# Field-pair interactions of a recommender: PE-array tile shapes of the slots and of the sums

### What is the reference?

```python
e = stack([tbl_f[ids[:, f]] for f in range(32)], axis=1)      # 2048 x 32 x 64
rows, cols = triu_indices(32, k=1)                            # 496 pairs
p, q = e[:, rows, :], e[:, cols, :]
pij = einsum('bpe,dpe,bpd->bp', p, kernel, q)                 # 2048 x 496
z = pij @ W.T + b                                             # 2048 x 256
h = concatenate([z, dense_ctx], axis=1)                       # 2048 x 272
h = maximum(h @ W_top1 + b_top1, 0)
h = maximum(h @ W_top2 + b_top2, 0)
y = h @ W_top3
```

### Which lines change?

Each slot and each batch is issued as two matmuls on 64x128 tiles of the array instead of eight on 64x32 tiles (the look-up of the first chunk: one 64-column tile a field instead of two of 32 columns). Each quad is summed by four matmuls on 128x32 tiles instead of eight on 64x32: the selector has two columns, one for each half of the rows, so both pairs of a block land in neighbouring rows of one bank. A group is 16 quads in one bank, and the groups use two banks in turn. Quads are summed two at a time, three units after the last slot of the second. The batched pairs have a group of their own, so the join is four plain transposes instead of 32 accumulating tile matmuls. The dense inputs lie in group 2, are loaded by four DMAs instead of eight as soon as that group is copied out, and come last among the terms of the first layer, whose terms wait for their own group each.

```diff
-GROUP_QUADS = 32
-HALVES = 2
+GROUP_QUADS = 16
...
+PHASE = 2
+assert NQUADS % PHASE == 0 and GROUP_QUADS % PHASE == 0
+
 RING = 3
-SUM_LAG = 4
+SUM_LAG = 3
...
-BATCHED_AT = NQUADS - (NGROUPS - 1) * GROUP_QUADS
-BATCHED_ROWS = BATCHED // (HALVES * 4)
-SPARE_AT = BATCHED_AT + BATCHED_ROWS
+SPARE_AT = 2 * (NQUADS - (NGROUPS - 1) * GROUP_QUADS)
 SPARE = 32 - SPARE_AT
-assert HALVES * 4 * SPARE == DENSE and BATCHED_ROWS % BATCHED_FIELDS == 0
-
-
-NSUMS = NGROUPS * HALVES
+assert 4 * SPARE == DENSE and BATCHED == P
+
+
+NSUMS = NGROUPS + 1
+DENSE_GROUP = NGROUPS - 1
+SUM_TERMS = [g for g in range(NSUMS) if g != DENSE_GROUP] + [DENSE_GROUP]
...
 def batched_row(m, c):
 
-    half, n = divmod(((m - BATCHED_ROWS_OF[0]) * 2 + c) * BATCHED_FIELDS, 4 * BATCHED_ROWS)
-    return half, n // BATCHED_ROWS * 32 + BATCHED_AT + n % BATCHED_ROWS
+    return ((m - BATCHED_ROWS_OF[0]) * 2 + c) * BATCHED_FIELDS
 
 
 def sum_rows():
     rows = [0] * (NSUMS * P)
     for n in range(NBLOCKS):
-        quad = n // 4
+        group, pos = divmod(n // 4, GROUP_QUADS)
         for half, pair in enumerate(block_pairs(n)):
-            rows[(quad // GROUP_QUADS * HALVES + half) * P + n % 4 * 32 + quad % GROUP_QUADS] = pair_index(*pair)
+            rows[group * P + n % 4 * 32 + 2 * pos + half] = pair_index(*pair)
...
-            quads = [q for q in range(NQUADS) if last_slot_of_quad(q) == which]
-            sums += [(at + SUM_LAG, ("sum", i, q)) for q in quads]
+            for last in (q for q in range(PHASE - 1, NQUADS, PHASE) if last_slot_of_quad(q) == which):
+                sums += [(at + SUM_LAG, ("sum", i, q)) for q in range(last - PHASE + 1, last + 1)]
...
-                sp.wait_ge(s_sums_out, (i + 1) * NSUMS)
-                for b in range(8):
-                    row = 32 * (b % 4) + SPARE_AT
-                    sp.dma_start(sums_sb[row:row + SPARE, NSUMS - HALVES + b // 4, 0:cols(i)],
+                sp.wait_ge(s_sums_out, i * NSUMS + DENSE_GROUP + 1)
+                for b in range(4):
+                    row = 32 * b + SPARE_AT
+                    sp.dma_start(sums_sb[row:row + SPARE, DENSE_GROUP, 0:cols(i)],
                                  dense_t[b * SPARE:(b + 1) * SPARE, at:at + cols(i)]).then_inc(s_dense, 16)
...
             def group_out(i, g):
-                if g < NGROUPS - 1:
-                    act.wait_ge(s_summed, i * NQUADS + GROUP_QUADS * (g + 1))
+                if g < NGROUPS:
+                    act.wait_ge(s_summed, i * NQUADS + min(GROUP_QUADS * (g + 1), NQUADS))
                 else:
                     act.wait_ge(s_joined, i + 1)
 
                 wait(act, s_layer, i * NOUTS)
-                for half in range(HALVES):
-                    nc.scalar.activation(sums_sb[:, g * HALVES + half, 0:cols(i)], sums[:, half, 0:cols(i)],
-                                         ACT.Copy).then_inc(s_sums_out, 1)
+                nc.scalar.activation(sums_sb[:, g, 0:cols(i)], sums[:, g % 2, 0:cols(i)],
+                                     ACT.Copy).then_inc(s_sums_out, 1)
...
-                        for e in range(0, EMB, QUARTER):
-                            col = c * EMB + e
-                            last = nc.tensor.matmul(bilinear[col:col + QUARTER, bank, :],
-                                                    tables_sb[0:parts, f, k, e:e + QUARTER],
-                                                    one_hot[0:parts, n % ONE_HOT_RING * 2 + c, :],
-                                                    start=k == 0, stop=k == TABLE_STEPS - 1, tile_position=(0, col))
+                        last = nc.tensor.matmul(bilinear[c * EMB:(c + 1) * EMB, bank, :], tables_sb[0:parts, f, k, :],
+                                                one_hot[0:parts, n % ONE_HOT_RING * 2 + c, :],
+                                                start=k == 0, stop=k == TABLE_STEPS - 1, tile_position=(0, c * EMB))
                     last.then_inc(s_looked_up, 1)
...
                 for row, double in ((0, low), (EMB, m)):
-                    for col in range(0, P, QUARTER):
-                        last = nc.tensor.matmul(bilinear[col:col + QUARTER, bank + row // EMB, 0:n],
-                                                k_sb[row:row + EMB, operand, col:col + QUARTER],
-                                                emb_t[row:row + EMB, double, 0:n], start=True, stop=True,
-                                                tile_position=(row, col))
+                    last = nc.tensor.matmul(bilinear[:, bank + row // EMB, 0:n], k_sb[row:row + EMB, operand, :],
+                                            emb_t[row:row + EMB, double, 0:n], start=True, stop=True,
+                                            tile_position=(row, 0))
                 last.then_inc(s_bilinear, 1)
...
                 for row in (0, EMB):
-                    for col in range(0, P, QUARTER):
-                        last = nc.tensor.matmul(bilinear[col:col + QUARTER, bank + row // EMB, :],
-                                                emb_t[row:row + EMB, m, t * P + col:t * P + col + QUARTER],
-                                                k_sb[row:row + EMB, operand:operand + len(BATCH_DOUBLES), :],
-                                                start=True, stop=True, tile_position=(row, col))
+                    last = nc.tensor.matmul(bilinear[:, bank + row // EMB, :],
+                                            emb_t[row:row + EMB, m, t * P:(t + 1) * P],
+                                            k_sb[row:row + EMB, operand:operand + len(BATCH_DOUBLES), :],
+                                            start=True, stop=True, tile_position=(row, 0))
                 last.then_inc(s_batch, 1)
 
+            def sum_bank(i, g):
+
+                wait(pe, s_sums_out, i * NSUMS + g - 1)
+                return g % 2
+
             def join(i):
 
                 pe.wait_ge(s_reduced, 2 * BATCHES_TO[i + 1])
-                for half in range(HALVES):
-                    for t in range(CHUNKS[i][1]):
-                        for col in range(0, P, QUARTER):
-                            last = nc.tensor.matmul(sums[col:col + QUARTER, half, t * P:(t + 1) * P],
-                                                    batch_sums[:, t, half, col:col + QUARTER], ident[:],
-                                                    start=False, stop=t == CHUNKS[i][1] - 1, tile_position=(0, col))
+                bank = sum_bank(i, NGROUPS)
+                for t in range(CHUNKS[i][1]):
+                    last = nc.tensor.transpose(sums[:, bank, t * P:(t + 1) * P], batch_sums[:, t, :], ident[:])
                 last.then_inc(s_joined, 1)
 
             def sum_quad(i, quad):
                 n = cols(i)
                 group, pos = divmod(quad, GROUP_QUADS)
-                if pos == 0:
-
-                    wait(pe, s_sums_out, i * NSUMS + group * HALVES)
+                bank = sum_bank(i, group) if pos == 0 else group % 2
                 pe.wait_ge(s_prod, i * NSLOTS + last_slot_of_quad(quad) + 1)
                 at = (i * NBLOCKS + 4 * quad) % PROD_BLOCKS
-                for half in range(HALVES):
-                    rows = slice(half * EMB, (half + 1) * EMB)
-                    for b in range(4):
-                        last = nc.tensor.matmul(sums[32 * b:32 * b + 32, half, 0:n], row_sel[rows, 31 - pos:63 - pos],
-                                                prod[rows, at + b, 0:n], start=pos == 0,
-                                                stop=pos == GROUP_QUADS - 1,
-                                                tile_position=(half * EMB, 32 * b))
+                for b in range(4):
+                    last = nc.tensor.matmul(sums[32 * b:32 * b + 32, bank, 0:n], pair_sel[:, 30 - 2 * pos:62 - 2 * pos],
+                                            prod[:, at + b, 0:n], start=pos == 0,
+                                            stop=pos == GROUP_QUADS - 1 or quad == NQUADS - 1,
+                                            tile_position=(0, 32 * b))
                 last.then_inc(s_summed, 1)
...
-                if k < H1_OUTS:
-                    pe.wait_ge(s_sums_out, (i + 1) * NSUMS)
-                elif k < H2_OUTS:
+                terms = SUM_TERMS if k < H1_OUTS else range(LAYER_TERMS[k])
+                if H1_OUTS <= k < H2_OUTS:
                     pe.wait_ge(s_layer_out, i * NOUTS + H1_OUTS)
-                else:
+                elif k >= H2_OUTS:
                     pe.wait_ge(s_layer_out, i * NOUTS + H2_OUTS)
-                for term in range(LAYER_TERMS[k]):
+                for term in terms:
                     if k < H1_OUTS:
-                        if term == NSUMS - HALVES:
-                            pe.wait_ge(s_dense, (i + 1) * (16 * 8))
+                        pe.wait_ge(s_sums_out, i * NSUMS + term + 1)
+                        if term == DENSE_GROUP:
+                            pe.wait_ge(s_dense, (i + 1) * (16 * 4))
```

(55 more changed lines are left out.)

### What did one profiled run look like?

How to read it: one execution, slowest core, us unless ns; L and a number is a source line. 1 busy time by engine, 2 the same in 40 slices (tenths; PEclk the granted TensorE clock), 3 DMA queues, 4 the chain that set the end, 5 groups by cost and what they waited for, 6 DMA issues and landing times.

```text
span 827.2 us, 30196 instructions
## 1 busy us (share of the span) xinstructions
PE 789.5 (95%) x12040; PEld 283.3 (34%) x12040; DVE 625.6 (76%) x580; ACT 556.1 (67%) x4205; POOL 472.6 (57%) x502
## 2 busy tenths in 40 slices
PE   4999899999879999999999999999999999999988
PEld 1333233333233333333333333333343333333333
DVE  4577699998746658999876666999877566999930
ACT  0113699998736669999535668999725776999701
POOL 5777777777777777777777777777773000000000
PEclk9999899999989999999999999999999999999999
DMA  9911111111111111111111111111110000000000
GB/s 255 366 49 28 29 28 30 30 28 30 27 31 27 29 28 29 30 28 30 27 31 27 29 28 29 30 29 30 27 31 17 2 2 2 3 3 3 2 4 0
DMA packets 21685, 30.81 MB, mean 37 GB/s; under 512 B 10898, under 2 KB 11410, under 8 KB 20904
## 3 DMA queue, kind: packets, MB, share of 16 engines
q0 software_dynamic: 15872, 16.28, 10.3%
q1 hardware_dynamic: 3512, 9.84, 3.3%
q10 hardware_dynamic: 2160, 2.76, 1.3%
HBM read 28.85 MB, written 0.01 MB: 35 GB/s over the span
## 4 chain that ended last, share of the span: by engine, by line
PE 69%; POOL 20%; issue 8%; DVE 1%; DMA 0%; ACT 0%; SPq 0%; DVEq 0%; POOLq 0%
PE bilinear L656 29%; PE sums L698 15%; POOL emb L403 13%; PE bilinear L724 11%; PE bilinear L670 10%; POOL emb_first L403 8%; PE bilinear L633 3%; PE sums L682 1%; DVE prod L554 1%; DVE prod L549 0%; DMA emb<-table,ids_sb 0%; SPq L377 0%; DVE prod L551 0%; DMA sums_sb<-dense_t 0%; ACT sums_sb L455 0%
## 5 line engine op out<-in xcount | busy, mean ns | idle before, releaser
L485 ACT ACTIVATE batch_prod<-batch_prod 128x64 f32<-128x64 f32 x2048 | 489.8, 243 | 19.7 <-DVE batch_prod L565 18.1
L554 DVE TENSOR_TENSOR prod<-bilinear,emb_t 128x1024 f32<-128x1024 f32 x352 | 417.3, 1218 | 88.0 <-PE bilinear L656 86.4
L403 POOL DMA_INDIRECT emb<-table,ids_sb x368 | 347.3, 944 | 112.1 <-issue 111.2
L656 PE MATMUL bilinear<-emb_t,k_sb 64*32 64x512 f32 x6144 | 390.5, 595 | 0.8
L485 ACT ACTIVATION_READ_ACCUMULATOR batch_prod<-batch_prod 128x1 f32 x2048 | 387.6, 189 | 0.0
L698 PE MATMUL sums<-prod,row_sel 64*32 64x512 f32 x2944 | 197.7, 593 | 1.2 <-DVE prod L551 0.9
L565 DVE TENSOR_TENSOR batch_prod<-bilinear,emb_first 128x1024 f32<-128x1024 f32 x128 | 155.9, 1218 | 56.3 <-PE bilinear L670 53.8
L656 PEld LDWEIGHTS bilinear<-emb_t,k_sb 64*32 64x32 f32 x6144 | 112.3, 107 | 211.4 <-issue 149.1
L403 POOL DMA_INDIRECT emb_first<-table,ids_sb x128 | 124.1, 969 | 44.9 <-issue 38.3
L670 PE MATMUL bilinear<-k_sb,emb_t 64*32 64x512 f32 x2048 | 137.6, 593 | 0.2 <-DVE prod L554 0.2
L444 ACT ACTIVATE emb_t<-bilinear 128x512 f32<-128x512 f32 x64 | 37.8, 590 | 117.6 <-PE bilinear L633 110.9
(11 more groups left out here) (30 smaller groups left out, 132.3 us busy)
## 6 DMA issues: line engine op xcount, KB each, us to landing
emb<-table,ids_sb POOLq DMA_INDIRECT x368, 2.4
k_sb<-k_slots SPq DMA_DIRECT2D x2, 1088.0 KB, 21.8
emb_first<-table,ids_sb POOLq DMA_INDIRECT x128, 2.4
k_sb<-k_slots SPq DMA_DIRECT2D x1, 1600.0 KB, 23.1
k_sb<-k_slots SPq DMA_DIRECT2D x1, 1472.0 KB, 20.0
sums_sb<-looked_ids SPq DMA_DIRECT2D x1, 1024.0 KB, 9.8
k_sb<-k_slots SPq DMA_DIRECT2D x1, 960.0 KB, 15.1
k_sb<-k_slots SPq DMA_DIRECT2D x1, 896.0 KB, 25.3
```

Of the source, the lines that this page charges most:

```text
L403: nc.gpsimd.indirect_dma_start(fields_of(i, j, t)[:, f % 2, :], None, tables[f], bass.IndirectOffsetOnAxis(ap=ids_sb[:, start + t, f:f + 1 ...
L485: last = nc.scalar.activation(products, products, ACT.Copy, accum_out=batch_sums[:, t, half, row + f:row + f + 1])
L554: last = nc.vector.tensor_tensor(prod[:, at:at + 2, 0:n], bilinear[:, bank:bank + 2, 0:n], emb_t[:, j:j + 1, 0:n].to_broadcast([P, 2, n]), ...
L656: last = nc.tensor.matmul(bilinear[col:col + QUARTER, bank + row // EMB, 0:n], k_sb[row:row + EMB, operand, col:col + QUARTER], emb_t[row: ...
```

### What were the times without the change?

| | |
|---|---|
| time, median of 3 runs | 828.31 us (827.88 to 828.64) |
| the profiled execution | 829.02 us, span 827.2 us |
| PE (TensorE matmul) | 789.5 us busy, 95%, 12040 instructions |
| PEld (weight load) | 283.3 us busy, 34% |
| DVE (VectorE) | 625.6 us busy, 76% |
| ACT (ScalarE) | 556.1 us busy, 67% |
| POOL (GpSimd) | 472.6 us busy, 57% |
| slots L656 | 6144 matmul instructions, 16 to a slot |
| batches L670 | 2048 matmul instructions, 16 to a batch |
| sums L698 | 2944 matmul instructions, 16 to a quad |
| all that PE waited for at a named releaser | 34.7 us (13.6 for gathered rows, 12.0 for the first one-hot block) |
| granted TensorE clock | 0.99 of full speed |

### Did it help?

The kernel now needs 5.4% more time.

The changed kernel takes 872.50 us (870.44 to 873.77, 8 runs), the one before in the same runs 827.87 us: a ratio of 1.0537, 95% interval 1.0526 to 1.0549, or 44.6 us more. Forecast were 841 us within 820 to 860: slower was right, but the forecast 13 us are less than a third of the 44.6 that came, and the time lies outside the range.

The account below looks back on a forecast made before the run. The prediction took TensorE, busy 95% of the span, to bound the kernel. From 828.3 us it added 22 for changes of tile shape and took off 9 for joins and the end: 841 us, 8 times in 10 within 820 to 860.

Parts of the forecast that it names:

- No gain from fewer, wider instructions: Slots, batches and sums on TensorE: small tiles already fill the array, so no gain expected per slot, batch or sum.
- The price of a change of shape: Between slots and pairs of sums: 0.14 us per change, 0.28 there and back, 92 times, less 4 us: +22 us.
- The savings: Joins, and the end with its dense load: -5.4 us from four shorter joins, about -4 us at the end; together -9.
- a unit follows the last without a gap: TensorE's slots, batches and sums: busy 95% of the span, units starting 0.85 to 0.86 us apart.
- The forecast's other side: Changes between the two tiled shapes cost nearly nothing, leaving only savings: 819 us; chance of faster by over 0.2%: 0.25.

### Why was the prediction wrong in its size?

**The main cause.** The change costs 44.6 us for two reasons of like size. Summing two quads in a row starves VectorE: that order alone, put into the kernel before with nothing else, took 856.9 instead of 828.4 us, 28.5 us. And slots and sums on tiles of different shapes empty the array between them: the changed kernel, which has the same order and the new shapes besides, took 872.5 us, 15.6 us more, and this is after 8 us saved by a shorter join and an earlier dense load, so the shapes cost some 24 us by these two runs. Each of these differences is smaller than its cause, since a slower kernel gets back waits of its own (see below). With one quad at a time, which makes nearly twice as many changes of shape, the changed kernel took 860.9 us, 32.5 us over the kernel before and yet 11.6 us less than with pairs.

**No gain from fewer, wider instructions: right.** A slot, a batch or a sum on eight 64x32 tiles, and a slot or a batch on two 64x128, takes 0.86 us wherever nothing interrupts it. A sum on four 128x32 tiles never stands between two of its own shape; the first of a pair takes 0.88 us, as a sum on eight 64x32 does behind a turn. The changed kernel with its slots put back on narrow tiles took 872.6 us, the same as with wide ones.

**The price of a change of shape: right in kind, a little low.** Forecast were 0.14 us each way, 92 ways there and back, less 4 us, so 22 us. The way into a pair of sums costs 0.122 us: the slot ahead takes 0.955 and the first sum 0.883 us instead of 0.858. The way out costs 0.218 us: second sum 0.972, next slot 0.962. These are the medians in the changed kernel but for the 0.955, the median of the slots ahead of a sum with one quad at a time. With pairs that median is 1.059, because most of those slots also start on an array that a wait for VectorE or another shape has just emptied, which costs them a further 0.10 us. With 79 ways in and 86 out the changes of shape come to 28 us. The Trainium skill says it in "TensorEngine Tiling (Array Packing)", Key Properties: changing the tiling mode, and not just the tile, drains TensorE. The traces agree, also between two shapes that both have 64 rows: with only the slots made wide and the sums left on 64x32 tiles the kernel took 871.2 us.

**The savings: right.** Forecast were 9 us from a shorter join and an earlier dense load. The three joins inside the kernel fell from 1.88 to 0.59 us (the first took 3.57 before, at a granted clock of 0.50), 3.9 us, and the end behind the last sum from 30.4 to 26.2 us, 4.1 us; together 8.

**What failed: the term that is missing.** The prediction reckoned TensorE's own path and said that a unit follows the last without a gap. It took that for a property of the work, and it was one of the order. In the stretch with batches, VectorE was busy 19.8 of every 20 us beside a TensorE busy for 20.0, so there was no slack in which VectorE could make up for idle time. Single sums, spread between the slots, kept VectorE fed. Two in a row take TensorE 1.7 us in which it makes nothing for VectorE, and the rows of slots between them grow twice as long; there TensorE makes a unit in 0.86 us, VectorE takes 1.13, and three PSUM bank pairs do not bridge the difference. So VectorE idles behind the sums, and TensorE waits ahead of them: of 353 slots and batches followed by another 116 took over 0.95 us with the order alone changed, against 14 of 277 before. VectorE starts a multiplication every 1.13 us when it has work, and in the trace of that order all 59 slots and batches that start 1.13 us after the one before start 0.05 to 0.06 us after VectorE has finished with their bank pair: TensorE runs at VectorE's pace. With VectorE's multiplication of each slot cut in half the same order took 824.0 us and 7 units over 0.95 us were left, which shows that it is VectorE's rate and nothing in TensorE. The shorter lag of the sums is innocent: alone it took 828.5 us.

**What a slower kernel gets back.** The kernel before lost time that the prediction left out: TensorE waited 13.6 us for gathered rows, and ran 17.0 us at half clock, at 43.6, 91.3 and 231.3 us, each time while it was idle or just behind that. The third is shown here, a line of the PE timeline and a window over the join behind it (PE busy, weight loads, DVE, ACT, POOL, then clock, DMA share, GB/s).

```profile
232.42 1.08 PE L633 MATMUL bilinear<-ident,emb 128*128 128x128 f32 x4 [5.83 <-DMA emb<-table,ids_sb]
```
```profile
233.00:237.00 4.00, 4.00 (x67) 3.05 (x65) 0.00 (x0) 0.60 (x1) 3.08 (x4) 0.50 0.14 30
```

In the changed kernel the wait is 6.2 us and the time at half clock 6.8 us, since a slower TensorE leaves the gathers more time: the wait is shorter in every slower kernel here (1.3 to 6.2 us), and 12.2 us in the one that took 824.0 us. That gives back 7.4 us and, if work at half clock takes twice as long, up to 5.1 more. It is not a saving of the change, but it is in every measured time.

**The sum, made anew.** An estimate from these numbers: 44.6 us measured, 8 us saved and 12.5 us given back make a cost of 65 us. The changes of shape are 28 of it, so 37 are left for the order. With the order alone 28.5 us were measured, and 9.7 (waits down to 3.9 us) and up to 3.4 (half clock for 10.2 us) given back: 42 us. The order thus costs some 5 us less where shapes change too. The traces say why: the slots and batches ahead of one that waits for VectorE take, over 0.86 us each, 26 us in all with the order alone and 19 in the changed kernel, since a TensorE slowed by changes of shape has less to wait for. The count of the changes can be tested in the same way: with one quad at a time there are 157 ways in and 176 out, 57.5 us at the prices above, and the 32.5 us measured, 8 saved and up to 17.2 given back make 57.7.

The forecast's other side, changes of shape that cost nearly nothing, at 819 us, is refuted: with the slots alone made wide and the order kept the kernel took 871.2 us.

### What carries over to other kernels?

When two engines are both full in a stretch and pass work through a short ring, the order of the work on one is part of the other's time: before bunching operations that feed nobody, ask how long the consumer can live on the ring, and compare that with the bunch. Tile shapes that fill the array equally differ only in what stands between them; count the changes of shape and price them from a place in the trace where the shape already changes. Pairing the sums halved the changes of shape, at 0.34 us for a way in and out, and the kernel still lost 11.6 us by it, because the gaps it opened on the other engine cost more.

### What did the runs show of the hardware?

- In float32 the first 64x128 unit behind another shape or a wait takes 0.96 us, its second half starting 0.53 instead of 0.43 us after its first; the first 64x32 or 128x32 unit takes 0.88 us, with 0.45 us. Wide tiles pay more to start.
- A slot or batch that waits for its bank pair starts 0.05 to 0.06 us after VectorE's read has ended: so all 92 that start 0.98 or 1.13 us after the one before in the changed kernel. The common 1.13 us is VectorE's own distance from one 128x1024 float32 multiplication to the next, and no price of a wait; with narrow tiles there are waiting units at 0.94, 1.04 and 1.08 us too.
- The cost of a change of shape does not hang on the number of rows: between 64x128 and 64x32 tiles, both of 64 rows, a sum took 1.02 instead of 0.86 us.
